# A ring of four shifted chunks, three spare chunks for the last pair's load, and the statistics chains in another order

## What was changed

Four chunks of `shifted` become a ring for pairs 1 to 3; a chunk of it is filled again once the group behind its last use is summed. Pair 0 still has seven chunks, and the three others of them (`spare`) hold chunks 0 to 2 of pair 3 afterwards: these are loaded as soon as pair 0's layer 0 is through, ahead of any store. The stores of pair 0's chunks 0 to 2 go behind pair 3's last load. The statistics of the next pair are taken in bursts of four or five pieces after every second group of pairs 1 and 2. After pair 0, the chain to pair 1's layer-0 weights goes ahead of the chain to pair 0's layer-1 weights; ScalarE takes four groups of pair 2 in place of three, and its squares come behind its group. The core of the diff:

```diff
 PAIR_BUFS = 3
+SHIFTED, SPARE = 4, 3
 L0_SLOTS, L1_SLOTS = 2, 2
...
 
-STATS_AFTER = [(0, 0, 0, 4, 0, 0, 4, 0, 4, 0, 4, 0, 4, 0), (1, 2, 2, 3, 2, 3, 3, 3, 3, 3, 3, 0, 0, 0),
-               (0, 0, 1, 2, 2, 2, 3, 3, 3, 4, 4, 4, 0, 0), (0,) * 14]
+STATS_AFTER = [(0, 0, 0, 4, 0, 0, 4, 0, 4, 0, 4, 0, 4, 0), (5, 0, 5, 0, 4, 0, 5, 0, 4, 0, 5, 0, 0, 0),
+               (5, 0, 5, 0, 4, 0, 5, 0, 4, 0, 5, 0, 0, 0), (0,) * 14]
 
...
 
-GROUPS_BY_SCALAR = [(1, 3, 5, 7, 9, 11, 13), (1, 3, 7, 11), (3, 7, 11), ()]
+GROUPS_BY_SCALAR = [(1, 3, 5, 7, 9, 11, 13), (1, 3, 7, 11), (1, 3, 7, 11), ()]
 
...
         pairs = [sb(f"pairs{b}", [P, PLANE]) for b in range(PAIR_BUFS)]
-        shifted = [sb(f"shifted{j}", [P, CHUNK]) for j in range(CHUNKS)]
+        shifted = [sb(f"shifted{j}", [P, CHUNK]) for j in range(SHIFTED)]
+        spare = [sb(f"spare{j}", [P, CHUNK]) for j in range(SPARE)]
         square_out = sb("square_out", [P, CHUNK], mybir.dt.bfloat16)
...
 
-        def pieces_of(t, g):
-            return t[:, g * GROUP:(g + 1) * GROUP].rearrange("p (b c) -> p b c", b=GROUP_PIECES)
-        def shifted_pieces(g):
-            return pieces_of(shifted[g // CHUNK_GROUPS], g % CHUNK_GROUPS)
+        def has_spare(n, j):
+            return n >= PAIR_BUFS and j < SPARE
+        def columns_of(n, first, end):
+            j = first // CHUNK
+            if has_spare(n, j):
+                return spare[j][:, first - j * CHUNK:end - j * CHUNK]
+            return pair(n)[:, first:end]
+        def group_of(n, g):
+            return columns_of(n, g * GROUP, (g + 1) * GROUP).rearrange("p (b c) -> p b c", b=GROUP_PIECES)
+        def shifted_chunk(n, j):
+            if n == 0:
+                return (shifted + spare)[j]
+            return shifted[((n - 1) * CHUNKS + j) % SHIFTED]
+        def shifted_free(n, j):
+            last_use = (n - 1) * CHUNKS + j - SHIFTED
+            return (last_use + CHUNKS + 1 if last_use >= 0 else j + 1) * CHUNK_GROUPS
+        def shifted_pieces(n, g):
+            first = g % CHUNK_GROUPS * GROUP
+            return shifted_chunk(n, g // CHUNK_GROUPS)[:, first:first + GROUP] \
+                .rearrange("p (b c) -> p b c", b=GROUP_PIECES)
 
...
 
-        chains = [("x", 0), ("x1", 0), ("x", 1)]
-        for n in range(2, PAIRS):
+        chains = [("x", 0)]
+        for n in range(1, PAIRS):
             chains += [("x", n), ("x1", n - 1)]
...
 
-        turns = x_turns(0) + [("stats", x1_chain(0)), ("mean", x1_chain(0))] + x_turns(1)
+        turns = x_turns(0) + [(kind, number) for kind in ("stats", "mean") for number in (x_chain(1), x1_chain(0))]
         for n in range(1, PAIRS):
...
             def load(n, j):
-                if n >= PAIR_BUFS:
+                if n >= PAIR_BUFS and not has_spare(n, j):
                     sp.wait_ge(stored[n % PAIR_BUFS][j], 16 * stores_of(j) * pair_uses(n - PAIR_BUFS))
+                elif n >= PAIR_BUFS:
+                    sp.wait_ge(l0_filled, GROUPS)
                 elif n == PAIR_BUFS - 1 and j == 0:
...
                     sp.wait_ge(w1_placed, 1)
-                sp.dma_start(pair(n)[:, chunk_span(j)], x_pairs[n, :, chunk_span(j)]) \
+                sp.dma_start(columns_of(n, j * CHUNK, (j + 1) * CHUNK), x_pairs[n, :, chunk_span(j)]) \
                     .then_inc(x_loaded[n % PAIR_BUFS][j], 16)
...
                 span = slice(first * GROUP, end * GROUP)
+                rows = columns_of(n, first * GROUP, end * GROUP)
                 if not swapped(first):
-                    sp.dma_start(out_pairs[n, :, span], pair(n)[:, span]).then_inc(done, 16)
+                    sp.dma_start(out_pairs[n, :, span], rows).then_inc(done, 16)
                 else:
-                    sp.dma_start(out_pairs[n, LOW, span], pair(n)[HIGH, span]).then_inc(done, 16)
-                    sp.dma_start(out_pairs[n, HIGH, span], pair(n)[LOW, span]).then_inc(done, 16)
+                    sp.dma_start(out_pairs[n, LOW, span], rows[HIGH, :]).then_inc(done, 16)
+                    sp.dma_start(out_pairs[n, HIGH, span], rows[LOW, :]).then_inc(done, 16)
 
...
                     load(n, j)
-            for n in range(PAIR_BUFS, PAIRS):
-                for j in range(CHUNKS + STORES_AHEAD):
-                    if j < CHUNKS:
-                        store(n - PAIR_BUFS, j)
-                    if j >= STORES_AHEAD:
-                        load(n, j - STORES_AHEAD)
-            for n in range(PAIRS - PAIR_BUFS, PAIRS):
+            for j in range(SPARE):
+                load(PAIRS - 1, j)
+            for j in range(SPARE, CHUNKS + STORES_AHEAD):
+                if j < CHUNKS:
+                    store(0, j)
+                if j >= SPARE + STORES_AHEAD:
+                    load(PAIRS - 1, j - STORES_AHEAD)
+            for j in range(SPARE):
+                store(0, j)
+            for n in range(1, PAIRS):
                 for j in range(CHUNKS):
...
                     if n > 0:
-                        pool.wait_ge(l0_filled, (n - 1) * GROUPS + (j + 1) * CHUNK_GROUPS)
+                        pool.wait_ge(l0_filled, shifted_free(n, j))
                     nc.gpsimd.indirect_dma_start(
-                        shifted[j][:], None, x_elements,
+                        shifted_chunk(n, j)[:], None, x_elements,
                         bass.IndirectOffsetOnAxis(ap=index[:, n, j:j + 1], axis=0),
...
                         square(n - 1, GROUPS - 1, GROUPS)
-                    elif g == GROUPS - 1:
-                        square(n, g - 1, g)
-                    elif g > 0 and g % CHUNK_GROUPS == 0:
-                        square(n, g - CHUNK_GROUPS, g)
 
...
                         layer0(n * GROUPS + g)
+                    late = 1 if 0 < n < PAIRS - 1 else 0
+                    if g >= CHUNK_GROUPS and g % CHUNK_GROUPS == late:
+                        square(n, at - CHUNK_GROUPS, at)
+                    if g == GROUPS - 1:
+                        square(n, g - 1, g)
                 if n == 0:
                     square(0, GROUPS - 1, GROUPS)
+                    x_root(1)
                     x1_root(0)
-                    x_root(1)
             square(PAIRS - 1, GROUPS - 1, GROUPS)
...
             x_bias(0)
-            edge(0, 1)
 
...
                         layer0(n, g)
-                    if g % CHUNK_GROUPS == 0 and 2 <= g // CHUNK_GROUPS + 2 < CHUNKS:
-                        edge(n, g // CHUNK_GROUPS + 2)
+                    if g % CHUNK_GROUPS == 0 and g // CHUNK_GROUPS + 1 < CHUNKS:
+                        edge(n, g // CHUNK_GROUPS + 1)
                     if n > 1:
...
 
-                    next_pieces(1, taken, PIECES - 6)
+                    next_pieces(1, taken, PIECES)
                     x1_moments(0)
-                    next_pieces(1, PIECES - 6, PIECES - 4)
+                    x_variance(1)
                     x1_variance(0)
-                    next_pieces(1, PIECES - 4, PIECES - 2)
-                    dve.wait_ge(w1_taken, 1)
-                    x1_weights(0)
-                    next_pieces(1, PIECES - 2, PIECES)
-                    x1_bias(0)
-                    x_variance(1)
                     x_weights(1)
...
                     x_bias(n + 1)
-                    edge(n + 1, 1)
+                if n == 0:
+                    dve.wait_ge(w1_taken, 1)
+                    x1_weights(0)
+                    x1_bias(0)
             x1_moments(PAIRS - 1)
...
                     layer0(n, g)
+                    if n == 1 and g == 0:
+                        x1_mean_product(0)
                     if n > 1:
...
                 if n == 0:
+                    x_group_stats(1)
                     x1_group_stats(0)
-                    x1_mean_product(0)
-                    x_group_stats(1)
                 if n + 1 < PAIRS:
```

More of the change, by code:

```diff
@@ L57 @@
 SKIPPED = float(1 << 25)
-assert PLANE % CHUNK == 0 and PIECE <= BANK and IMAGES * IMAGE + 2 * HALO < 1 << 24
+assert PAIRS == PAIR_BUFS + 1 and SHIFTED + SPARE == CHUNKS and PLANE % CHUNK == 0 and PIECE <= BANK and IMAGES * IMAGE + 2 * HALO < 1 << 24
 assert all(sum(pieces) == PIECES for pieces in STATS_AFTER[1:-1])
@@ L322, in piece_of @@
         def piece_of(n, g, k):
-            return pieces_of(pair(n), g)[:, k, :]
+            return group_of(n, g)[:, k, :]
         block = ctx.enter_context(nc.Block())
@@ L384, in _ @@
             for j in range(CHUNKS):
-                nc.gpsimd.memset(shifted[j][:], 0.0).then_inc(shifted_cleared, 1)
+                nc.gpsimd.memset(shifted_chunk(0, j)[:], 0.0).then_inc(shifted_cleared, 1)
             pool.wait_ge(matrices_ready, 1)
@@ L413, in square @@
                 at = squares % SQUARES
-                nc.scalar.activation(square_out[:, 0:(end - first) * GROUP], pair(n)[:, first * GROUP:end * GROUP],
+                nc.scalar.activation(square_out[:, 0:(end - first) * GROUP], columns_of(n, first * GROUP, end * GROUP),
                                      ACT.Square, bias=shift_guess[:, n % 2, :],
@@ L424, in layer1 @@
```

(16 more changed lines are left out.)

## The program it belongs to

```python
def _L0_conv_ref(x, weight, bias, offsets):      # every input channel is shifted by its own (dh, dw), zero padded
    x_padded = jnp.pad(x, ((0, 0), (0, 0), (P, P), (P, P)))
    ...
    sampled = x_padded[:, c_idx[:, None, None], h_idx[:, :, None], w_idx[:, None, :]]
    return jnp.einsum('bchw,co->bohw', sampled, weight) + bias[None, :, None, None]

def _L1_conv_ref(x, weights):
    w_full = _expand_weights(weights)            # 64 x 64
    return jnp.einsum('oc,bchw->bohw', w_full, x)

def _gn(v, G=32, eps=1e-5): ...                  # two channels to a group, over all rows and columns

x = x + _L0_conv_ref(_gn(x), L0_conv_weight, L0_conv_bias, L0_conv_offsets)   # x is (64, 64, 112, 112) f32
x = x + _L1_conv_ref(_gn(x), L1_conv_weights)
```

## Where the time went without the edit

| | before |
|---|---|
| median of 3 runs | 241.01 us (239.86 to 244.42) |
| the profiled execution | 238.21 us; span 236.4 us on its slowest core |
| spans of the eight cores | 233.0 to 236.4 us |
| busy: TensorE, VectorE, ScalarE, GpSimd | 69%, 68%, 47%, 18% of the span |
| DMA, mean over the span | 69.15 MB, 293 GB/s |

### One profiled run, no edit

One profiled execution on the slowest core, in us unless ns is written; L12 is line 12 of the kernel. 1 busy time (PEld: TensorE's weight loads), 2 busy tenths in 40 slices (PEclk: granted clock), 3 DMA queues, 4 the chain that ended last, 5 costly groups with the idle time before them and its releaser, 6 DMA issues. The chain is left out here.

```text
span 236.4 us, 3968 instructions; the slowest of 8 cores (233.0 to 236.4 us)
## 1 busy us (share of the span) xinstructions
PE 162.2 (69%) x1516; PEld 80.0 (34%) x1516; DVE 160.5 (68%) x398; ACT 111.8 (47%) x145; POOL 41.6 (18%) x49
## 2 busy tenths in 40 slices
PE   0130049999126999896979988755999999799000
PEld 0130025553012645433435433222655544244000
DVE  2998862789974467997758869945497787547200
ACT  2020000999500397876807794365144666666100
POOL 8941720000640022111100001611000000000000
PEclk9999999999655899999999999998899999999755
DMA  5999999999999999999999976999996467599996
GB/s 101 291 318 325 291 290 314 334 334 340 326 334 331 340 328 337 333 297 292 326 325 330 335 274 184 312 330 307 300 389 246 162 154 239 187 269 330 324 319 201
DMA packets 13267, 69.15 MB, mean 293 GB/s; under 512 B 3032, under 2 KB 3160, under 8 KB 13248
## 3 DMA queue, kind: packets, MB, share of 16 engines
q1 hardware_dynamic: 9056, 51.63, 67.4%
q0 software_dynamic: 4032, 17.27, 23.3%
q10 hardware_dynamic: 160, 0.00, 0.0%
HBM read 51.63 MB, written 25.69 MB: 327 GB/s over the span
## 5 line engine op out<-in xcount | busy, mean ns | idle before, releaser
L799 PE MATMUL slot<-pairs,w_plain 64*64 64x448 f32 x200 | 87.6, 567 | 8.2 <-DVE pairs L659 5.0
L800 PE MATMUL slot<-pairs,w_plain 64*64 64x448 f32 x200 | 87.7, 568 | 0.0
L754 PE MATMUL slot<-shifted,w_swapped 64*64 64x448 f32 x200 | 85.3, 552 | 0.0
L753 PE MATMUL slot<-shifted,w_swapped 64*64 64x448 f32 x200 | 84.9, 549 | 0.1
L774 PE MATMUL l_slot<-pairs,w_scaled 64*64 64x448 f32 x200 | 80.0, 549 | 0.1
L775 PE MATMUL l_slot<-pairs,w_scaled 64*64 64x448 f32 x200 | 79.9, 549 | 0.0
L557 DVE BATCH_NORM_STATS2 bn<-pairs 128x6 f32<-128x448 f32 x112 | 61.7, 612 | 3.7 <-DMA pairs<-in_x 3.6
L659 DVE TENSOR_SCALAR_CACHE_REDUCE pairs<-slot,bias 128x896 f32<-128x896 f32 x39 | 44.7, 1146 | 27.4 <-PE slot L754 26.8
L414 ACT ACTIVATE square_out<-pairs,shift_guess 128x1792 bf16<-128x1792 f32 (+1 forms) x32 | 51.2, 1598 | 20.5 <-DVE pairs L659 19.3
L398 POOL DMA_INDIRECT shifted<-in_x,index x28 | 27.9, 996 | 119.8 <-PE slot L754 63.2
L425 ACT ACTIVATE pairs<-l_slot,bias 128x896 f32<-128x896 f32 x39 | 37.7, 994 | 17.1 <-PE l_slot L775 17.1
(11 more groups left out here) (124 smaller groups left out, 173.1 us busy)
## 6 DMA issues: line engine op xcount, KB each, us to landing
pairs<-in_x SPq DMA_DIRECT2D x28, 896.0 KB, 18.6
out<-pairs SPq DMA_DIRECT2D x28, 448.0 KB, 7.3
out<-pairs SPq DMA_DIRECT2D x12, 896.0 KB, 8.1
out<-pairs SPq DMA_DIRECT2D x8, 224.0 KB, 5.2
shifted<-in_x,index POOLq DMA_INDIRECT x28
params<-in_parameters SPq DMA_DIRECT2D x2, 119.5 KB, 3.3
offs<-in_offsets ACTq DMA_DIRECT2D x2, 0.5 KB, 2.2
```

The costliest lines, as they stand in the source:

```text
L753: nc.tensor.matmul(into[HIGH, :], weight[LOW, :], piece[LOW, :], start=False, stop=True)
L754: ins = nc.tensor.matmul(into[LOW, :], weight[HIGH, :], piece[HIGH, :], start=False, stop=True)
L799: nc.tensor.matmul(into[LOW, :], weight[LOW, :], piece[LOW, :], start=True, stop=False)
L800: ins = nc.tensor.matmul(into[HIGH, :], weight[HIGH, :], piece[HIGH, :], start=True, stop=False)
```

## Expected

The prediction took the DMA and, wherever data and weights are there, TensorE to bound the kernel by turns. Its terms summed as 241 - 7 - 2 + 1 = 233 us, with a range of 225 to 241 us.

## Measured

Run time went down by 1.5%.

The changed kernel takes 236.63 us (median of four runs, 235.8 to 237.56) where the kernel before takes 240.5 (median of four, 239.86 to 244.42). The ratio is 0.985 with a 95% interval of 0.9804 to 0.9896: a gain of 1.5%, about 4 us, where 8 us were forecast. Medians here are of all runs and ratios of the fast runs alone, since in some runs, of any of these kernels, cores show a lower clock and the time is some per cent longer.

A forecast was written before the change was run, and what follows sets the result against it.

The forecast's parts named there:

- The step that failed: From 140 to 170 us, end of pair 2 and start of pair 3: earlier loads win 7 of TensorE's missing 8.6 us.
- bursts as a danger for the two layer-0 slots: Five-piece bursts hold VectorE, half a microsecond of TensorE each for some ten; with late gathers 246 us; slower: chance 0.12.
- The term for the turned chains: Behind pair 0, pair 1's weights go ahead of layer 1's weights: an estimated 2 us more won.
- The term for the ring: Gathers start later, as each waits for a chunk four back: 1 us lost for a late one.
- The DMA bound: Over the whole kernel, queues are busy 90.7% of 236.4 us, that is 214 us, and no bytes go away.

## Afterwards

### Why the prediction was wrong on the size, and right on the direction

**The result in one line.** The kernel became 1.5% faster, 240.5 to 236.63 us, where 3.3% were forecast, 241 to 233 us. 236.63 lies within the range given, 225 to 241 us.

**The step that failed: TensorE's shortage taken for a shortage of data.** The forecast took 7 of the 8.6 us that TensorE lacks between 140 and 170 us as won, because pair 3's loads would land earlier. The loads did land earlier: on the mean of eight cores VectorE waited 1.2 us for loads before and 0.0 after. But its waits for data were small ahead of pair 3's weights, and what stood in that place was mostly its own work. Pair 3's weights came at 158.5 us in place of 159.5, 1.1 us earlier and not 7. Over the three stretches TensorE lacked 6.9 us on the mean of eight cores before and lacks 4.5 after, so 2.4 us came back. A row of the kernel before pointed to it: VectorE was busy for 8.96 us of the ten from 140 to 150 on the slowest core (9.7 on the mean), while TensorE was busy for 6.82.

**What was right in it.** Late data did cost something behind pair 3's weights. In the kernel before, GpSimd held pair 3's gathers back until one of pair 3's loads had landed, and issued the first at 144.10 us on one core, after 26.45 us of waiting. On the mean of eight cores VectorE then waited 3.1 us for these gathers, all of it after the weights were written. In the changed kernel the same gather left at 139.34 us, and this wait is below 0.1 us. But the ring put 3.1 us of other gather waits ahead of pair 3's weights, for the last chunks of pair 2, where there were none. The waits were moved more than removed.

**The main cause.** The weights of the next pair hang on VectorE, which in one fixed order takes 28 pieces of statistics, empties more than half of the layer-0 slots (the buffers that TensorE's layer-0 products fill) and corrects the edges. The change reorders this work and takes next to nothing from it; its busy time on the slowest core is 159.6 us of the span after and 160.5 before. With seven of the 28 pieces left out for pairs 2 and 3, VectorE was busy for 151.9 us, 7.7 less for the 14 pieces. Pair 2's weights came 3.0 us earlier, after the first 3.9 us of this, and pair 3's 6.2 us, after all of it. The kernel took 231.66 us, 5.0 less, with the DMA as full as with the pieces. So VectorE's work was, for the larger part, on the path that sets the end, and as the change left this work as it was, it won 1.5% and not 3.3%. A part of the 5.0 us may go through TensorE's clock: 27 products to a core were slow there, 44 with the pieces.

**The gap at the end of pair 1.** TensorE has the product of the statistics in its own order behind group 12, and the last burst of five pieces (105.56 to 108.29 us on one core) ends after TensorE has come there. All eight cores show 3.1 us between two starts of products there, between 105 and 111 us, of which 2.6 us are idle; in the kernel before TensorE idled 1.1 us for the same product. Behind the gap the granted clock is 0.70 from 110 to 120 us on the slowest core and 0.83 to 0.85 on six others; on one it stays at 1.00. In that stretch there are products at 1.2 GHz, which take 0.95 us in place of 0.54. Before, the clock was 1.00 there on all eight. A gap of the same kind stands at the end of pair 2, with 2.3 to 3.5 us idle for the product of pair 3's statistics and the clock at 0.83 to 0.85 from 150 to 160 us on six cores. There the kernel before was no better: it idled up to 1.1 us for that product and 2.4 us for one further down the chain, with the clock at 0.72 to 0.84 from 160 to 170 us on five cores. From 60 us on 44 products to a core were slow, 25 before, though the mean granted clock over the whole span is 0.93 in both. The Trainium skill, "TensorE: Matmul & The Clock Gate", section "What's actually happening", says that the throttled clock is the default and that activity releases it; the trace agrees, with the clock down behind a gap and back at 1.00 from 120 us on. With the seven pieces left out the wait for the moments on one core fell from 2.58 to 0.48 us, and the clock stayed at 1.00 from 100 to 120 us on all eight. The forecast had bursts as a danger for the two layer-0 slots, not for this chain. What the gap costs by itself was not isolated.

**The term for the turned chains, 2 us, was too large.** The change puts the chain to pair 1's layer-0 weights ahead of the chain to pair 0's layer-1 weights. Pair 1's weights came 0.4 us earlier on the mean. The last pieces end 0.7 us earlier, but reading the other chain's variance was put into the middle of this one, so that aggregate to weights takes 4.5 us in place of 4.2.

**The term for the ring, 1 us of loss, was about right for the full change and hid a large condition.** VectorE waits 3.2 us for gathers after, 4.2 before, so the size came out partly by luck: the late gathers that it foresaw came, and others went. On all eight cores the chain of waits that ends last passes through one of them, for the last chunk of pair 2, issued at 134 to 136 us and 12.1 to 16.4 us on its way. Moving three stores out of the gathers' way brought the waits to 1.2 us, pair 3's weights 0.8 us earlier and the last large product 0.3 us, and left the time at 236.42 us. But the ring and the spare chunks alone, with the edges corrected two chunks ahead as before, took 251.64 us beside 241.16, with 15.3 us of such waits; with the edges one chunk ahead and nothing else they took 240.35 beside 242.69, with 0.8 us of waits. The small line in the diff that moves the edges is what makes the ring affordable.

**Where the gain comes from.** Neither half of the change, as they were split, has it: the buffers alone are 10 us slower, and the new schedule with the old buffers took 246.15 us, ratio 1.026, as its bursts waited 9.2 us for pair 3's loads. Only together do both waits stay small, 3.2 us in sum against 5.4 before; 1.1 us of the gain is there when pair 3's weights come, and 2.0 us when the last large product starts. The 0.9 us between the two fits the gathers of pair 3, for which nothing waits any more. That the smaller waits are the gain fits these numbers, but it is argued from them and not shown by a run of its own. The split hides something too: with the edges one chunk ahead the buffers had a ratio of 0.9809 to the kernel before, in an interval of 0.9567 to 1.005 that leaves open whether they have the whole gain or none. What the bursts give or cost by themselves stays open: with the old portions the full change took 239.34 us beside 242.69, in an interval too wide to tell.

**The DMA bound, 214 us for the bytes that have to move, was read rightly.** The same bytes fill 92.6% of the span after and 90.7% before, and the thin stretch from 180 to 190 us went from 0.47 to 0.92 of full on the slowest core, and from 0.63 to 0.81 on the mean of eight. It bounds what can be reached, but it was not what set the time.

### What to carry to other kernels

When an engine idles in a stretch, look at what every other engine does in the same stretch before the idle time is called the price of late data: from 140 to 150 us the kernel before had VectorE at 90% beside TensorE at 68%. Waits for data count where they stand: those ahead of the pair's weights hold back all of the next pair, those behind them only what is left of it. To take a part of the suspected work away is the cheap way to see what sets the end; it gave 5.0 us here for 7.7 us of work. A smaller ring of buffers moves the gathers to later, so every in-order engine that touches the gathered data ahead of its use has to come later by as much; here one chunk of distance was worth 10 us (251.64 us against 240.35). Two halves of a change that each lose can win together, so a half that is tried alone says little about the whole.

### What the hardware showed that was not expected

With the DMA at full share, a gather of one chunk lands long after it is issued. On the slowest core of the full change the chain of waits has this link, and the second line is a store that was issued between 128 and 137 us (its size, and the us until it landed).

```profile
136.18 14.95 DMA shifted<-in_x,index
...
out<-pairs SPq DMA_DIRECT2D x1, 896.0 KB, 29.7
```

All gathers together fill 24.1% of the 16 engines' span for 28 chunks, 2.0 us each, and around this one GpSimd issued one about every 5 us (130.77, 136.18, 141.10). So about three of them are on their way at a time, which is some 6 us of work, and the rest of the 15 us goes by this estimate to the other queue's loads and stores, which took 66.4% of the engines' time from 120 to 160 us beside the gathers' 32.9%. The Trainium skill, "DMA: Bandwidth & Descriptors", section "Queues, rings and completion order", says that each DMA engine takes turns between the queues that have work; the trace agrees in so far as such a gather is slowed and not held back until the stores ahead are through, as it landed at 151 us and the store not before 157.

VectorE's statistics come cheaper in a row. One piece takes 0.61 us alone and five take 2.73 us, 0.55 each:

```profile
63.76 0.61 DVE L557 BATCH_NORM_STATS2 bn<-pairs 128x6 f32<-128x448 f32 x1
...
105.56 2.73 DVE L595 BATCH_NORM_STATS2 bn<-pairs 128x6 f32<-128x448 f32 x5
```

The first line is of the kernel before, the second of the changed one.
